# Operands of a three-pass matmul kept in 16 bits instead of float32r, in the last expert stage of an eight-core transformer kernel

**Trace summary.** How to read it: one execution, slowest core, us unless ns; L and a number is a source line. 1 busy time by engine, 2 the same in 40 slices (tenths; PEclk the granted TensorE clock), 3 DMA queues, 4 the chain that set the end, 5 groups by cost and what they waited for, 6 DMA issues and landing times.

```text
span 139.0 us, 3056 instructions; the slowest of 8 cores (138.5 to 139.0 us)
## 1 busy us (share of the span) xinstructions
PE 129.2 (93%) x1001; PEld 111.6 (80%) x1005; DVE 104.4 (75%) x355; ACT 71.8 (52%) x170; POOL 51.2 (37%) x56
## 2 busy tenths in 40 slices
PE   6986999998999999898999999979999999999992
PEld 2464778787776877456898999979999999999992
DVE  1589999998999661894977797798789756766673
ACT  3053799898757786626765564333343433332230
POOL 8406679899071969512740447002000000000000
PEclk9999999999999999999999999999999999999999
DMA  3758989300034398100000000000000010000001
GB/s 115 186 125 200 274 207 292 127 2 5 0 98 128 114 243 233 47 2 0 5 0 0 0 0 5 2 2 0 0 5 0 5 38 0 2 5 0 0 0 38
DMA packets 5073, 8.71 MB, mean 63 GB/s; under 512 B 671, under 2 KB 2848, under 8 KB 5040
## 3 DMA queue, kind: packets, MB, share of 16 engines
q1 hardware_dynamic: 4834, 8.16, 22.0%
q0 software_dynamic: 80, 0.29, 0.9%
q10 hardware_dynamic: 144, 0.07, 0.2%
HBM read 8.25 MB, written 0.26 MB: 61 GB/s over the span
## 4 chain that ended last, share of the span: by engine, by line
PE 75%; DVE 16%; ACT 4%; issue 3%; DVEq 0%; ACTq 0%
PE bank L1672 14%; PE bank L308 8%; PE bank L309 8%; PE bank L310 8%; PE bank L1364 6%; PE bank L1526 5%; PE bank L1375 3%; PE bank L1386 3%; DVE a_mx L954 2%; DVE a_ss L960 2%; PE bank L1509 2%; DVE a_qz L1182 2%; PE bank L1437 1%; PE bank L1497 1%; PE bank L1651 1%
## 5 line engine op out<-in xcount | busy, mean ns | idle before, releaser
L809 ACT ACTIVATE si<-bank 128x256 f32<-128x256 f32 x48 | 18.4, 384 | 32.7 <-PE bank L310 32.6
L1672 PE MATMUL bank<-l_w,gated 128*128 128x128 f32 x192 | 28.6, 274 | 0.0
L1134 DVE TENSOR_TENSOR gated<-bank,si 128x256 f32<-128x256 f32 x48 | 20.1, 419 | 7.3 <-ACT si L809 6.5
L1672 PEld LDWEIGHTS bank<-l_w,gated 128*128 128x128 f32 x192 | 25.2, 191 | 0.0
L308 PE MATMUL bank<-xh,w1l 128*128 128x256 f32 x48 | 17.7, 369 | 0.0
L601 POOL TENSOR_TENSOR a_p<-a_p 77x512 f16<-77x512 f32 x13 | 14.8, 1153 | 2.3 <-ACT a_p L700 2.0
L309 PE MATMUL bank<-xl,w1h 128*128 128x256 f32 x48 | 13.5, 282 | 0.0
L310 PE MATMUL bank<-xh,w1h 128*128 128x256 f32 x48 | 13.5, 281 | 0.0
L308 PE MATMUL bank<-xh,w2l 128*128 128x256 f32 x48 | 13.5, 281 | 0.0
L309 PE MATMUL bank<-xl,w2h 128*128 128x256 f32 x48 | 13.5, 281 | 0.0
L310 PE MATMUL bank<-xh,w2h 128*128 128x256 f32 x48 | 13.5, 281 | 0.0
(11 more groups left out here) (219 smaller groups left out, 311.5 us busy)
## 6 DMA issues: line engine op xcount, KB each, us to landing
ring<-in_w SPq DMA_DIRECT2D x8, 384.0 KB, 10.6
l_w<-in_w SPq DMA_DIRECT2D x4, 384.0 KB, 8.5
wf<-in_wf SPq DMA_DIRECT2D x1, 526.5 KB, 5.2
ring<-in_ws SPq DMA_DIRECT2D x2, 256.0 KB, 7.8
we<-in_ws SPq DMA_DIRECT2D x1, 512.0 KB, 10.1
a_wa<-in_wa SPq DMA_DIRECT2D x3, 128.0 KB, 4.3
wl<-in_wl SPq DMA_DIRECT2D x1, 265.0 KB, 5.6
x<-in_x SPq DMA_DIRECT2D x1, 256.0 KB, 3.2
```

Source lines behind the costliest of these rows:

```text
L809: nc.scalar.activation(si[:, n % 2, :], bank_h1[n % 2][:, 0:GT], ACT.Silu).then_inc(si_ready.sem, 1)
L1134: nc.vector.tensor_tensor(out, bank_h2[n % 2][:, 0:GT], si[:, n % 2, :], ALU.mult)\
L1672: made = nc.tensor.matmul(sum_at(k, t), ag[:, n % 4, t * T:(t + 1) * T], w3[:, c * 128:(c + 1) * 128], start=first and (final or t == 0), ...
```

**Timings so far.**

- median of 3 runs: 141.1 us
- profiled execution: 140.78 us
- its span, slowest core: 139.0 us
- spans of all cores: 138.5 to 139.0 us
- granted TensorE clock, all cores: 0.998 to 1.0
- last stage (first h1 matmul to the last store): about 71.7 to 139.0 us
- TensorE matmul busy: 129.2 us (93%)
- VectorE busy: 104.4 us (75%)
- ScalarE busy: 71.8 us (52%)
- GpSimd busy: 51.2 us (37%)

**Computes.**

```python
def _swiglu(u, w1, w2, w3):
    h = jnp.einsum('...d,hd->...h', u, w1)
    v = jnp.einsum('...d,hd->...h', u, w2)
    return jnp.einsum('...h,dh->...d', jax.nn.sigmoid(h) * h * v, w3)
...
out = _swiglu(x, Ws1, Ws2, Ws3)
h1 = jnp.einsum('bsd,ehd->ebsh', x, W1)
h2 = jnp.einsum('bsd,ehd->ebsh', x, W2)
eo = jnp.einsum('ebsh,edh->ebsd', jax.nn.sigmoid(h1) * h1 * h2, W3)
out = out + jnp.einsum('ebsd,bse->bsd', eo, weights)
```

**Modification.** The high parts of w1 and w2 are kept as float16 and the low parts as bfloat16; both parts of the input are kept as float16. The number of passes, of copies and of subtractions stays, and so do the order and the waits. The float32r parts of the first expert layer (`ws`) stay as they are, so the shared GpSimd function picks the view by piece.

```diff
     def vector_low(self, nc, dve, g, bank, high, low):
         dve.wait_ge(self.high.sem, self.high.upto(g))
-        nc.vector.tensor_tensor(low, bank[:, 0:self.n * T], high.bitcast(F32), ALU.subtract).then_inc(self.low.sem, 1)
+        nc.vector.tensor_tensor(low, bank[:, 0:self.n * T], high, ALU.subtract).then_inc(self.low.sem, 1)
...
-        w1h, w1l = sb("w1h", [128, W1C], F32R), sb("w1l", [128, W1C], F32R)
-        w2h, w2l = sb("w2h", [128, W1C], F32R), sb("w2l", [128, W1C], F32R)
+        w1h, w1l = sb("w1h", [128, W1C], F16), sb("w1l", [128, W1C], BF16)
+        w2h, w2l = sb("w2h", [128, W1C], F16), sb("w2l", [128, W1C], BF16)
...
-        xh1, xl1 = sb("xh1", [D, G, GT], F32R), sb("xl1", [D, G, GT], F32R)
+        xh1, xl1 = sb("xh1", [D, G, GT], F16), sb("xl1", [D, G, GT], F16)
...
                 def piece_low_(i):
                     pool.wait_ge(piece_high.sem, i + 1)
-                    nc.gpsimd.tensor_tensor(piece(low_of, i), came(i), piece(high_of, i).bitcast(F32), ALU.subtract)\
+                    high = piece(high_of, i)
+                    nc.gpsimd.tensor_tensor(piece(low_of, i), came(i), high.bitcast(F32) if i < small else high,
+                                            ALU.subtract)\
                         .then_inc(piece_low.sem, 1)
```

**Outcome.** Change in run time: -1.4%.

The kernel after took 138.97 us (138.8 to 139.1) against 140.99 us for the kernel before: a ratio of 0.9856 with a 95% interval of 0.9838 to 0.9873, 2.0 us less. The profiled execution's slowest core spans 137.0 us instead of 139.0.

A forecast was written before the change was run, and what follows sets the result against it. TensorE was taken to bound the last stage; 2.0 us saved on 288 matmuls, less 0.1 us of longer waiting for VectorE, gave 141.1 - 1.9 = 139.2 us, range 138.0 to 140.9.

The forecast's parts named there:

- TensorE bounds the stage, so the spacing of its matmuls counts: Last stage: TensorE busy all the time from 100 to 105 us, so what each of 288 matmuls adds to the chain counts.
- What a 16-bit pass takes: Split passes of 256 columns: 0.112 us in 16 bits against 0.119 in float32r; 288 x 0.007 = 2.0 us go.
- No cost for changing the kind of matmul: Each step passing from float32 to 16 bits and back: 0.11 us a pass and nothing more, as in the first attention.
- A faster TensorE waits a little longer for VectorE, 0.1 us: VectorE's dense stretch, second group's attention around 90 to 95 us: a longer TensorE wait takes 0.1 us off the gain.
- The slower rival: Alternating float16 and bfloat16 weights, or 16-bit and float32, costs 50 ns in each of 48 steps, 2.4 us: 141.6 us; slower 0.06.
- The rival of no change: The 12 ns excess belongs to any weight load under a 256-column matmul, not float32r: no change; within 0.3% 0.14.
- Copies and subtractions are worth nothing: Copies and subtractions keep their element counts and run ahead of need; nothing counted for them.

**Why the prediction was right in its total, and which of its terms were off.**

The forecast was 139.2 us, from 288 matmuls spaced 7 ns closer, and 138.97 us came out of 140.99.

**TensorE bounds the stage, so the spacing of its matmuls counts: right, and the main cause.** The change saved 2.0 us because each of the 288 split passes of 256 columns (six in each of 48 steps) adds 0.109 us in 16 bits instead of 0.119 us in float32r. With the 16-bit parts made as in the change but the passes on float32r data, the kernel took 141.14 us, 1.0007 times the kernel before (0.9998 to 1.0017); that gives the whole gain back.

**What a 16-bit pass takes: mis-sized.** The prediction divided the time of six bfloat16 filler matmuls of 512 columns by six, found 5 ns beyond their columns at 2.4 GHz and put them on 256 columns, 0.112 us. But the first of the six, which stands behind float32 matmuls of 8 columns, took about 15 ns more than the others; these are rows of the chain of before over two windows:

```profile
58.36 0.23 PE bank L1364
...
58.59 1.08 PE bank L1364 x5
```

The other five took 1.08 / 5 = 0.216 us, less than 3 ns beyond their columns. Blocks of one kind of matmul, added behind the last product of the kernel after, measured 0.109 us for float16 of 256 columns, 2.5 ns beyond, and 0.216 us for 512. The term is 288 x 9.4 ns = 2.7 us, not 2.0. The Trainium skill, page "TensorE: Matmul & The Clock Gate", section "Back-to-back issue gap", gives N / 2.4 + 2.5 ns as the distance between matmuls at the full clock when weight loads are left out, an estimate of 109.2 ns for 256 columns. The trace agrees for float16, with 0.109 us, and for float32r measures 0.1186. The same section's sustained spacing for streams of loads and matmuls, about 81 ns at 128 columns and 131 ns at 512, is not what the float16 blocks show (56 and 216 ns with a load before each matmul), and the measurement decides.

**No cost for changing the kind of matmul: right for the steps' float32 products, and missed for another place.** In a step the prediction looked at float32 beside 16 bits, and no cost shows there: the four float32 instructions add 0.45 us before and after (1.158 - 6 x 0.1186 = 0.446, and 1.102 - 6 x 0.1092 = 0.447). But the matmul that spreads the gates in 16 of the 48 steps stayed float32r between 16-bit passes. In a block of float16 and float32r in turn a change of kind cost 8.6 ns on average, and a step with the gate matmul shrank by 0.036 us instead of 0.056. That is 16 x 0.020 = 0.3 us that the sum lacked. With the gate matmul in float16 too, those steps fell from 1.237 to 1.212 us and the kernel to 138.45 us.

**A faster TensorE waits a little longer for VectorE, 0.1 us: right in kind, 0.2 us in the trace.** TensorE's wait for the second group's attention grew from 0.73 to 0.87 us, and an earlier one at about 74.5 us, which the prediction did not count, from 0.22 to 0.27. They were 0.87 and 0.27 us in the change and in both variants of it (low parts in float16, gate matmul in float16), and 0.73 and 0.21 in the one with float32r passes, so they go with the passes. The VectorE work in front of the longer wait, from the update of x to the end of `l_ex`, keeps its length (89.84 to 92.07 us before, 89.57 to 91.81 after), while TensorE's own step beside it got 0.056 us shorter. The other 0.08 us or so of that wait were not traced to a cause.

**The slower rival, a cost for alternating float16 and bfloat16 weights: refuted.** With all weight parts in float16 the kernel took 138.98 us, the same, and in blocks the mixed weights were 0.110 us apart against 0.109.

**The rival of no change, that the excess belongs to any load under 256 columns: refuted.** In the blocks, each matmul with a load of its own, float16 was 0.109 us apart and float32r 0.1186.

**Copies and subtractions are worth nothing: borne out, to a tenth or two.** GpSimd's subtraction became 0.18 us shorter, and the run with float32r passes kept that and won nothing. Its steps were 7 to 9 ns longer than those of before, some 0.3 us in all, and its stage 0.2 us longer, so no more than a tenth or two from elsewhere can hide in it.

The sum then closes: 32 x 0.056 + 16 x 0.036 = 2.37 us off the steps, 0.19 us back in the waits, 2.18 us; the stage is 2.12 us shorter and the kernel 2.0 us. The main term was 0.7 us too small, 0.3 us for the gate steps was missing, and the waits were 0.1 us too small. These errors cancel in part. The mechanism was right; that 139.2 us came within 0.23 us of the measured time is partly luck.

**Weight load or streaming?** The load is what the profile makes look different, as these rows of the change and of the kernel before show (duration min/median/max ns):

```profile
L308 PEld LDWEIGHTS bank<-xh,w2l x48: 95/98/98, 72.2 to 132.1; 128*128 128x128 bf16 x48
```

```profile
L308 PEld LDWEIGHTS bank<-xh,w2l x48: 187/188/192, 72.1 to 134.0; 128*128 128x128 f32 x48
```

The same page of the Trainium skill, in the section "Weight-path perf modes — Fast Weight Load (FWL) and DoubleRow", says that a load of 128 columns that are not float32 has a faster mode, measured on trn2 at about twice the speed; 98 against 188 ns agrees. But at 256 columns the load is the smaller share of the gain. A float32r load of half the columns, 134 ns long, brought 1.9 of the 9.4 ns, and the difference between the kinds grew with the columns streamed, to 16.7 ns at 512. By a line through these two widths 7.3 of the 9.4 ns go with the columns and 2.1 do not, an estimate that agrees with the 1.9. At 128 columns it is the other way round: float32r is 0.112 us apart and float16 0.056, and float32 instructions of only 8 columns are 0.11 us apart too in the kernel before (three add 0.34 us), so there the load most likely sets the pace. What in the array makes float32r columns slower stays open.

**What to carry to other kernels.**

Where TensorE is busy without a gap, read the distance between matmuls from the chain, not their durations, and compare it with the columns at the granted clock: what is left over times the count is what another operand kind can bring. Take that distance from the middle of a row of equal matmuls: the first one behind another kind can take some 15 ns more, and over six matmuls of 512 columns this made 2.5 ns look like 5. For float16 the excess was the same 2 to 3 ns at 128, 256 and 512 columns; for float32r it grew from 12 ns at 256 to 19 ns at 512. And when passes go from float32r to 16 bits, take the lone float32r matmuls between them along, or pay for two changes of kind around each (here 0.02 us a step).

**What the runs showed of the hardware that was not expected.**

- float32r of 128 columns is no faster than a float32 instruction of that width: 0.112 us, twice the 0.056 us of float16; at 256 columns it takes only 9% longer (0.1186 against 0.1092 us).
- Float32 instructions of 8 columns, each with a load of 128 weight columns, are 0.11 us apart, as far as those of 128 columns.
- Going between float16 and float32r costs 8.6 ns each time on average, most of it on the 16-bit matmul behind; float16 to bfloat16 weights, and the float32 products of 128 columns beside 16-bit passes, cost nothing measurable. A 512-column bfloat16 matmul behind float32 ones of 8 columns did take 0.23 us instead of 0.216.
- GpSimd's subtraction of 128x768 elements took 1.65 us with a float16 input and a bfloat16 output, 1.83 us with float32r for both.
